# A new order of the PE's work in the first cross-attention: three small blocks in one run, four projections in one run

**Profile.** How to read it: one execution, slowest core, us unless ns; L and a number is a source line. 1 busy time by engine, 2 the same in 40 slices (tenths; PEclk the granted TensorE clock), 3 DMA queues, 4 the chain that set the end, 5 groups by cost and what they waited for, 6 DMA issues and landing times. The chain is left out here.

```text
span 1189.2 us, 18291 instructions
## 1 busy us (share of the span) xinstructions
PE 1117.5 (94%) x7382; PEld 842.9 (71%) x7382; DVE 551.4 (46%) x1134; ACT 469.3 (39%) x888; POOL 249.8 (21%) x237
## 2 busy tenths in 40 slices
PE   7999999999999999998999999998899986798958
PEld 6667777777777777787877887674477764578846
DVE  5012222222224444436464226767245556667687
ACT  4333333354443333431103222754356666145221
POOL 0001111000000000403344650950010000473253
PEclk9999999999999999999999999999999998899979
DMA  8023323142423332507222315440835532220031
GB/s 320 22 91 136 144 89 142 54 162 89 162 89 116 123 112 90 196 27 254 77 80 78 93 51 215 175 149 37 327 127 203 213 134 81 72 70 1 1 98 45
DMA packets 57988, 141.11 MB, mean 119 GB/s; under 512 B 5296, under 2 KB 14640, under 8 KB 53296
## 3 DMA queue, kind: packets, MB, share of 16 engines
q1 hardware_dynamic: 46816, 110.31, 26.9%
q10 hardware_dynamic: 11088, 29.63, 6.7%
HBM read 101.12 MB, written 38.80 MB: 118 GB/s over the span
## 5 line engine op out<-in xcount | busy, mean ns | idle before, releaser
L194 PE MATMUL bank<-ahead_ctx_hi,ahead_w_hi 128*128 128x512 f32 x384 | 160.7, 418 | 10.8 <-DVE ahead_w_lo L794 8.0
L194 PE MATMUL bank<-ahead_ctx_hi,ahead_w_lo 128*128 128x512 f32 x384 | 151.7, 395 | 0.0
L194 PE MATMUL bank<-ahead_ctx_lo,ahead_w_hi 128*128 128x512 f32 x384 | 151.5, 394 | 0.0
L825 DVE CUSTOM_DVE_ANT_0 xa_prob<-bank,xa_bias 128x512 f32<-128x512 f32 x64 | 41.7, 689 | 173.9 <-PE bank L606 164.0
L194 PEld LDWEIGHTS bank<-ahead_ctx_hi,ahead_w_hi 128*128 128x128 f32 x384 | 73.1, 190 | 55.9 <-issue 33.1
L410 ACT ACTIVATE xa_v<-bank 128x512 f32<-128x512 f32 x64 | 38.4, 600 | 174.2 <-PE bank L194 174.2
L194 PE MATMUL bank<-xa_wv_hi,ahead_ctx_hi 128*128 128x512 f32 x256 | 104.5, 408 | 0.0
L194 PE MATMUL bank<-xa_wv_lo,ahead_ctx_hi 128*128 128x512 f32 x256 | 101.2, 395 | 0.0
L194 PE MATMUL bank<-xa_wv_hi,ahead_ctx_lo 128*128 128x512 f32 x256 | 101.0, 394 | 0.0
L281 ACT ACTIVATE ahead_staging<-bank 128x512 f32<-128x512 f32 x64 | 38.1, 595 | 141.9 <-PE bank L194 137.1
L194 PEld LDWEIGHTS bank<-ahead_ctx_hi,ahead_w_lo 128*128 128x128 f32 x384 | 72.8, 190 | 16.0
(11 more groups left out here) (302 smaller groups left out, 2366.6 us busy)
## 6 DMA issues: line engine op xcount, KB each, us to landing
ahead_staging<-in_ff_w SPq DMA_DIRECT2D x32, 512.0 KB, 4.4
ahead_kv_d<-ahead_staging ACTq DMA_DIRECT2D x64, 256.0 KB, 2.0
xa_kv<-ahead_kv_d SPq DMA_DIRECT2D x8, 2048.0 KB, 8.2
xa_ctx_raw<-in_ctxT SPq DMA_DIRECT2D x32, 256.0 KB, 3.4
ahead_ctx_d<-ahead_ctx_hi SPq DMA_DIRECT2D x6, 1024.0 KB, 5.6
ahead_ctx_d<-ahead_ctx_lo SPq DMA_DIRECT2D x6, 1024.0 KB, 7.5
ahead_ctx_hi<-ahead_ctx_d ACTq DMA_DIRECT2D x6, 1024.0 KB, 7.9
ahead_ctx_lo<-ahead_ctx_d ACTq DMA_DIRECT2D x6, 1024.0 KB, 10.8
```

The source lines that it names most:

```text
L194: last = pe.matmul(out, lhsT[i], rhs[j], start=start and n == 0, stop=stop and n == 2)
L825: dve.tensor_tensor_reduce(prob[:, slot, :], core.bank[BS[r]][:, :], bias[:, :], -scale, 3.0e38, ALU.add, ALU.min, neg_max[:, slot:slot + ...
```

**Starting point.**

| what | before |
|---|---|
| median time of 3 runs | 1187.73 us |
| the profiled execution's own time | 1191.02 us |
| its span in the profile | 1189.2 us |
| PE busy | 1117.5 us (94%) |
| DVE busy | 551.4 us (46%) |
| ACT busy | 469.3 us (39%) |
| mean granted TensorE clock | 0.977 of full |
| PE busy from 80 to 480 us (slots 0 to 27, nearly) | 400.00 of 400.00 us, granted clock 1.00 |
| PE busy from 535 to 560 us (into the next stage) | 20.06 of 25.00 us, granted clock 0.93 |

**Computes.**

```python
x = x + _L0_xattn_ref(_layernorm(x, axis=-1), ctx_1024, ctx_1024, mask_BxSxS2_bk1, 0, W_Q, W_K, W_V, W_O)
# inside, for each batch:
Q = (input_Q @ W_Q);  K = (input_K @ W_K);  V = (input_V @ W_V)      # 512 -> 1024, 16 heads
scores = einsum('bhqd,bhkd->bhqk', Q, K) / sqrt(64)
scores = where(attn_mask, -1e9, scores)
attn = softmax(scores, axis=-1)
context = einsum('bhqk,bhkd->bhqd', attn, V)
return context @ W_O
...                # then the mixer, a ternary FFN, a second cross-attention, retention, channel mix
```

**Change tried.** On TensorE a slot `G` becomes: values of `G-1`, scores of `G+1`, transposes of `G`, then the four projections of the slot without a break. The scores of group 0 move ahead of the last four V projections of batch 0, right behind the query projection. VectorE and ScalarE follow the same order. The slots of the last batch have one run of four ahead quarters each (before: three and one); the two quarters between the last transposes and the last values are gone as such, and the stage ends with four quarters after the output projection instead of two. The total of matmuls is the same. The product for the ternary weights and its readers move by one slot.

```diff
@@ TensorE
-            ahead_quarters = {G: (3, 1) for G in range(self.LAST, self.LAST + groups)}
-                return (("k", 2 * g),), (("k", 2 * g + 1),), (("v", 2 * g), ("v", 2 * g + 1))
+                return (("k", 2 * g), ("k", 2 * g + 1), ("v", 2 * g), ("v", 2 * g + 1)) if b < B - 1 else ()
...
-                for u in range(nv // 2, nv):
-                    project_v0(u)
...
-                for b in range(B):
-                    for g in range(groups):
-                        G = groups * b + g
-                        first, second, third = tasks(b, g)
-                        scores(b, g)
-                        for kind, i in first:
-                            project(b + 1, kind, i)
-                        if G == self.LAST:
-
-                            pe.wait_ge(self.v_done, nv * B)
-                        before, between = ahead_quarters.get(G, (0, 0))
-                        ahead.tensor(pe, AHEAD, before)
-                        if G:
-                            transposes(G - 1)
-                        ahead.tensor(pe, AHEAD, between)
-                        for kind, i in second:
-                            project(b + 1, kind, i)
-                        if G:
-                            values(G - 1)
-                        if G == 18:
-                            tern.totals(pe, core.bank[BO][:, 256:258])
-                        for kind, i in third:
-                            project(b + 1, kind, i)
-                transposes(ALL - 1)
-                ahead.tensor(pe, AHEAD, 2)
+                scores(0, 0)
+                for u in range(nv // 2, nv):
+                    project_v0(u)
+                for G in range(ALL):
+                    b, g = divmod(G, groups)
+                    if G == 20:
+                        pe.wait_ge(tern.mean_done, 1)
+                    if G:
+                        values(G - 1)
+                    if G + 1 < ALL:
+                        scores(*divmod(G + 1, groups))
+                    transposes(G)
+                    if G == 19:
+                        pe.wait_ge(o_done, G)
+                        tern.totals(pe, core.bank[BO][:, 256:258])
+                    for kind, i in tasks(b, g):
+                        project(b + 1, kind, i)
+                    if G == self.LAST:
+
+                        pe.wait_ge(self.v_done, nv * B)
+                    if G >= self.LAST:
+                        ahead.tensor(pe, AHEAD, 4)
                 values(ALL - 1)
...
-                ahead.tensor(pe, AHEAD, 2)
+                ahead.tensor(pe, AHEAD, 4)
@@ ScalarE
-                for c in (2, 3):
-                    self.split_ctx_hi(act, 1, c)
-                for u in range(nv // 2, nv):
-                    self.copy_v(act, V0[u % 2], 0, u)
...
+                for c in (2, 3):
+                    self.split_ctx_hi(act, 1, c)
+                for r in range(per_ch):
+                    exp(0, r)
+                for u in range(nv // 2, nv):
+                    self.copy_v(act, V0[u % 2], 0, u)
+                for G in range(ALL):
+                    b, g = divmod(G, groups)
+                    copy_probT(G)
+                    if G + 1 < ALL:
                         for r in range(per_ch):
-                            exp(G, r)
...
+                            exp(G + 1, r)
+                    if b < B - 2:
+                        self.split_ctx_hi(act, b + 2, g)
+                    if G > self.LAST + 1:
+                        split_out_hi(G - 2)
+                    ahead.scalar(act, AHEAD, G >= self.LAST)
+                    for kind, i in tasks(b, g):
+                        copy_projection(b + 1, kind, i)
...
@@ VectorE
+                for G in range(ALL):
+                    b, g = divmod(G, groups)
+                    if G:
+                        copy_out(G - 1)
+                    if G + 1 < ALL:
+                        dve.wait_ge(bias_done, (G + 1) // groups + 1)
+                        mask_scores(G + 1)
                         for r in range(per_ch):
-                            normalise(G, r)
...
+                            normalise(G + 1, r)
...
```

More of the change, by code:

```diff
@@ L469, in run @@
             V0 = (0, 1)
-            ahead_quarters = {G: (3, 1) for G in range(self.LAST, self.LAST + groups)}
             def tasks(b, g):
-                if b >= B - 1:
-                    return (), (), ()
-                return (("k", 2 * g),), (("k", 2 * g + 1),), (("v", 2 * g), ("v", 2 * g + 1))
+                return (("k", 2 * g), ("k", 2 * g + 1), ("v", 2 * g), ("v", 2 * g + 1)) if b < B - 1 else ()
             def number(b, kind, i):
@@ L744, in copy_projection @@
                         self.copy_v(act, bank, b, i)
[L746 to L749, removed]
-                        for r in range(per_ch):
-                            exp(G, r)
[L752 to L766, removed]
+                for c in (2, 3):
[8 more added lines that the diff above has]
+                    if G + 1 < ALL:
+                        for r in range(per_ch):
+                            exp(G + 1, r)
[6 more added lines that the diff above has]
+                        copy_projection(b + 1, kind, i)
+                    if 10 <= G < 18:
+                        for n in range(2 * (G - 10), 2 * (G - 10) + 2):
+                            tern.sum_piece(act, n)
                 for G in (ALL - 2, ALL - 1):
@@ new lines, in _ @@
+                dve.wait_ge(bias_done, 1)
+                mask_scores(0)
+                for r in range(per_ch):
+                    normalise(0, r)
+                for G in range(ALL):
[5 more added lines that the diff above has]
+                        mask_scores(G + 1)
+                        for r in range(per_ch):
+                            normalise(G + 1, r)
+                    if g == groups - 2 and b < B - 1:
+                        dve.wait_ge(s_done, pairs * (b + 1))
+                        mask_bias(b + 1)
+                    if b < B - 2:
+                        self.split_ctx_lo(dve, b + 2, g)
+                    if G > self.LAST + 1:
+                        split_out_lo(G - 2)
+                    if G == 18:
+                        tern.both_sums(dve)
+                    if G == 19:
+                        tern.means(dve, core.bank[BO][:, 256:258])
+                    if 19 <= G < 27:
+                        for n in range(2 * (G - 19), 2 * (G - 19) + 2):
+                            tern.quantise(dve, n)
```

**After the run.** The edit saved 0.54% of the run time.

The changed kernel takes 1180.56 us (median of 5 runs, 1180.0 to 1182.7) against 1187.40 us for the kernel before beside it (5 runs): ratio 0.9946, 95% interval 0.9931 to 0.996, that is 5 to 8 us less. The profiled execution took 1181.55 us, its span 1179.7 us.

The account below looks back on a forecast made before the run. TensorE's own sequence was taken to bound the first attention. Slots 6 us, last batch 1.3, weight wait 0.5 and stage boundary 1, less 1 at the start, gave about 8 us less: 1180.0 us, range 1176.5 to 1184.5.

Parts of the forecast that it names:

- the values' pair of breaks: In each slot, changes from large matmuls into the values and back out: together 0.20 us above the cadence, expected to go.
- the transposes': In each slot, the pair of changes around the transposes: 0.08 us expected to go, an excess on the way out only.
- a join: Scores directly followed by transposes in the new slot: 0.06 us allowed as a cost against the saved breaks.
- the second join: Scores to transposes in each slot: 0.08 us saved at the transposes' break, against 0.06 us allowed for joining.
- a join without a price: Values directly followed by scores: 1.08 us from start to start, as before a large matmul, so called free.
- The start: Behind the query projection, the first scores wait for the last copy of the queries: about 1 us lost.
- The last batch: Each slot there loses one break and a short wait for the probability copies: about 1.3 us gained.
- the wait for the ahead weights: In the last batch, a 0.5 us wait of TensorE for these weights is covered.
- The stage boundary: Two ahead quarters (1.4 us) behind the output projection fill some of TensorE's 3.2 us wait for VectorE: about 1 us gained.
- The rival that did not come: Joined fp32 blocks cost as much as the breaks; start and boundary take the rest: about 1187.5 us; within 0.2% chance 0.09.

**Why the prediction was right.**

**The main cause.** The kernel is 6.8 us faster (1187.40 to 1180.56), for the most part because TensorE changes the shape of its array one time less in every slot. The projections and the transposes use the whole array of 128x128, the scores quarters of it (64x64), the values halves (128x64). Before, a slot had three small blocks, each between projections: four changes of shape, and 14.47 us. Now values, scores and transposes stand in one run: three changes (into the values, values to scores, scores to transposes) and 14.22 us, with the same matmuls, at full granted clock and with no wait for another engine in either. Over the 27 slots that hold all three blocks in both kernels that is 391.0 us before (95.98 to 486.98) and 384.2 us after (99.01 to 483.17), 6.8 us; that this is also the difference of the medians is chance, as the sum below shows. The proof is a set of variants of the changed kernel. With the three blocks set apart again, four changes, the slot took 14.53 us and the total was that of the kernel before (ratio 1.0002, interval 0.9986 to 1.0019). With scores and transposes joined and the values alone, also four, it took 14.46 us. With values and scores joined and the transposes alone, three, it took 14.27 us. With the three blocks apart the softmax still ran one group ahead, so the new software order by itself gains nothing; it is what makes the join possible.

**The size per slot.** The prediction read the steps of starts at each border, took 0.20 us for the values' pair of breaks and 0.08 us for the transposes', gave 0.06 us back for a join, and said 0.22 us a slot. It was 0.25. The 0.20 was right. The 0.08 was read from a step that costs nothing in sum (see below) and that stands in the new slot too, 0.31 us from 400.80 to 401.11; what goes instead is the step behind the scores, which took 0.34 us (401.16 to 401.50) and was not priced. The right sum has the way out of the values and the way into and out of the scores, 0.12 + 0.09 + 0.11, less 0.06: 0.26 us. So the second join was read wrongly: 0.02 us net were forecast for it, 0.05 measured (14.27 to 14.22 us), and only because it is small either way did the error not show. The prices read after the result held for each border by itself: with only values and scores joined they gave 14.27 us and the slot took 14.27; with only scores and transposes joined they gave 14.43 and it took 14.46. A single price for each break would have said 14.35 for both.

**What a border is, in the trace.** The loads of weights on TensorE show it (start, length, idle before and what ended it), first in the kernel before:

```profile
400.14 0.21 PEld L606 LDWEIGHTS bank<-xa_k,xa_q_all 64*64 64x64 f32 x8 [0.36 <-issue]
401.16 0.19 PEld L194 LDWEIGHTS bank<-ahead_ctx_hi,ahead_w_hi 128*128 128x128 f32 x1 [0.81 <-issue]
403.79 1.02 PEld L617 LDWEIGHTS bank<-consts,xa_prob 128*128 128x128 f32 x8
407.73 1.01 PEld L632 LDWEIGHTS bank<-xa_probT,xa_v 128*64 128x64 f32 x32 [0.35 <-issue]
```

The first load of the scores and that of the values, at 400.14 and 407.73, do not start until their first matmul does, 0.31 to 0.32 us behind the start of the last large one, and so does the first large load behind the scores, at 401.16. The transposes use the whole array, as the projections do: their first load at 403.79 starts together with the last large matmul, 0.23 us ahead of their own first, and nothing is lost. The changed kernel has the same transposes behind the scores:

```profile
398.93 0.21 PEld L600 LDWEIGHTS bank<-xa_k,xa_q_all 64*64 64x64 f32 x8
399.94 0.86 PEld L611 LDWEIGHTS bank<-consts,xa_prob 128*128 128x128 f32 x8 [0.81 <-issue]
```

Now their first load, at 399.94, starts only with their first matmul (399.95), and so does that of the scores behind the values (398.93). Here the type stays fp32 and the shape changes, at 403.79 the type changes (fp32r to fp32) and the shape stays. So it is the change of the array's shape that keeps a load from being hidden behind the matmul in front of it. The first load of the transposes stands behind a semaphore in the program in both places, so that is not the difference either. A block of still another shape was not tried.

The way out of the transposes looked like a price of 0.08 us and is none. Their last matmul, in a window that opens behind the others, is this one of the kernel before:

```profile
404.78 0.27 PE L617 MATMUL bank<-consts,xa_prob 128*128 128x128 f32 x1
```

The first large matmul starts 0.03 us later, at 404.81, where the transposes' own cadence is 0.11 us, and the next one 0.31 us later, at 405.12, where the cadence is 0.23. Together 0.34 us, as without a border.

The Trainium skill, page "TensorEngine Tiling (Array Packing)", section "Key Properties", says: "Mode switching requires drain". By that rule each change of the array's shape costs, also one between two tiled shapes, and the transposes' border with a projection does not; the trace agrees (0.23 us into the transposes, 0.31 to 0.32 into scores and values, and 0.10 from values to scores). The change from values to scores hides in the step of the values' last pair of matmuls. These are the last two pairs of the changed kernel, each seen through a window that opens behind the one before it, and the last pair of the kernel before, which a projection follows:

```profile
398.71 0.29 PE L626 MATMUL bank<-xa_probT,xa_v 128*64 128x64 f32 x4
398.77 0.23 PE L626 MATMUL bank<-xa_probT,xa_v 128*64 128x64 f32 x2
398.93 0.66 PE L600 MATMUL bank<-xa_k,xa_q_all 64*64 64x512 f32 x4
...
408.66 0.23 PE L632 MATMUL bank<-xa_probT,xa_v 128*64 128x64 f32 x2
408.81 0.50 PE L194 MATMUL bank<-xa_wv_hi,ahead_ctx_hi 128*128 128x512 f32 x1
```

Pair to pair takes 0.06 us, the last pair to the scores 0.16, and to a projection 0.15 to 0.16 as well. So 1.08 us from values to scores is not a join without a price, as the prediction has it, but one with the same 0.10 us that leaving the values costs anyway. What the join saves is the other half: the long step of the first large matmul (0.12 us) and the new entry into the scores (0.09 us).

**The start.** The first scores were said to lose about 1 us behind the query projection. TensorE waits 0.7 us there for ScalarE's last copy, and from the start of the last two query matmuls (71.75; 71.54 before) to the first slot's scores (85.87; 83.69 before) 14.12 us go by instead of 12.15, of which 1.02 are the moved scores: 0.95 us lost.

**The last batch.** About 1.3 us were expected of its slots and 0.5 of the wait for the ahead weights. Of the two together 1.5 us came: from its first block to the output projection TensorE took 28.31 us before (486.98 to 515.29) and 23.64 after (483.17 to 506.81), and of the difference 1.02 us are scores, 0.79 transposes and 1.4 two quarters that stand elsewhere now. A slot of the last batch went from 6.06 to 5.88 us, and the weight wait from 0.55 us to about 0.1.

**The stage boundary.** Two ahead quarters behind the output projection instead of before the last values were to bring about 1 us, by filling some of the 3.2 us for which TensorE waits for VectorE. They brought 1.4 us, but in another place: the wait that they fill is one of 1.74 us ahead of the next stage's first matmul, which the prediction did not name. With the two quarters put back, the time from the output projection to that matmul stayed at 25.22 us with idle time up from 0.37 to 1.74 us, and the quarters were paid before it. The wait for VectorE ahead of the convolution comes later and was not filled: 3.21 us before and 3.77 after. With the same tail it was anything from 2.62 to 3.84 us in the other traces, so its 0.56 us are not the change's.

**The sum.** 6.8 - 0.95 + 1.5 + 1.4 = 8.7 us is what the output projection gains (it starts 8.5 us earlier in the trace, after a start that was 0.2 us late), 8 were forecast, of them 6 in the slots. At the convolution 7.9 us are left. The medians then show 6.8 us, interval 5 to 8. What is between is not more than the scatter of the later stages: the convolution alone took 14.1 us in three profiled executions and 15.6 to 15.8 in five, by the granted clock after the wait before it. That the forecast of 1180.0 us lies within 0.6 us of the median is therefore luck in part; the direction and the size of some 8 us in this stage are not.

**The rival that did not come.** Joined fp32 blocks of different shapes might have cost as much as the breaks did. They cost less: values to scores has one change of shape where the break had two, and the transposes behind the scores took 0.85 us instead of 0.79, against the 0.11 us that a large matmul pays there.

**What to carry to other kernels.**

A TensorE that is shown as fully busy may still lose time at each change between large matmuls and small tiled ones: read the steps of starts, not the lengths, and compare them with the cadence on both sides of the border, until it is back: a long step behind a short one may cost nothing. Count the changes of the array's shape, not the blocks. Price every border by itself before you move blocks: here 0.20 of the 0.25 us a slot came from joining the two blocks that use part of the array (the slot with that join alone took 14.27 us), and with the values left alone almost nothing was left of the gain. Filler work is best put where the next stage's first matmul already waits, and an effect of a few us in one stage is better judged from starts within that stage than from totals that scatter by as much.

**What the hardware showed that was not expected.**

- A whole-array fp32 block (the transposes) is entered from fp32r projections at no cost (step 0.23 us, the cadence) and left at none (0.03 + 0.31 us, where 0.11 + 0.23 is the cadence), while blocks that use a half or a quarter of it are entered at 0.31 to 0.32 us. Alone between projections the transposes cost only 0.05 us a slot more than in the joined run.
- The change from values (128x64) to scores (64x64) costs 0.10 us, the same as the first step out of the values to a projection, and shows in no row of a timeline whose blocks are merged.
- Behind a wait of 2.6 to 3.8 us the granted clock in the convolution stayed at 1.00 in some executions and fell in others, to a mean of 0.79 between 547 and 555 us in one; the 256 matmuls took 14.1 or 15.6 to 15.8 us. The length of the wait doesn't sort the traces: 14.1 us came behind 2.62, 2.81 and 3.41 us, the longer time behind 3.06, 3.16, 3.21, 3.77 and 3.84 us.
